# Load order of the first tiles, two norms and TensorE's dummy matmuls in the prologue of a two-graph attention kernel

### What does this kernel compute?

```python
# x: (16, 512, 384) f32, adj: (16, 512, 512) f32; 12 heads of 32
h = relu(layernorm(x))
q, k, v = h @ Wq + bq, h @ Wk + bk, h @ Wv + bv          # split in heads
s = q @ k.T / sqrt(32) + beta * adj                      # per head
p = softmax(where(adj > 0, s, -9e15))
x = x + p @ v
h = relu(layernorm(x))
for layer in range(2):
    a = softmax(h @ h.T / sqrt(384)) * adj
    a = a / (a.sum(-1) + 1e-10)
    ctx = (a above diag) @ (h @ Wl.T + bl) + diag(a) * (h @ Ws.T + bs) + (a below diag) @ (h @ Wr.T + br)
    h = relu(layernorm(ctx) * g + b)
x = x + h
```

### What was edited?

ScalarE's queue loads x tiles 1 and 3 first, then the two constants; SyncE's loads x tiles 0 and 2, then the first columns of WQ and of WK (WK's were on ScalarE's queue). In VectorE's order the norm of tile 1 comes ahead of the moments of tiles 2 and 3, and that of tile 3 ahead of the low half of WQ. ScalarE scales the constants behind the fourth turned tile. TensorE does 0, 2, 7 and 3 dummy matmuls ahead of turned tiles 0 to 3 and 4 ahead of the first projection, now before the wait for the bank; each raises the semaphore that nobody waits for.

```diff
--- before.py
+++ after.py
@@ -83,7 +83,7 @@
 AHEAD = 2
 EXP_AHEAD = 0
 
-WARM_FIRST, WARM_BETWEEN = 12, 1
+WARM_FIRST, WARM_TURNS, WARM_FOLD = 12, (0, 2, 7, 3), 4
 
 
 
@@ -100,10 +100,10 @@
         SLOTS[kind, b, first + k] = slot
 
 
-put("co", 0, -26.8)
+put("co", 0, -24.2)
 put("la", 0, -323.5, -156.6, -124.3, -115.7, 46.5, 48.2, 50.5, 54.3, 68.7, 69.4, 71.2, 71.2, 89.8, 91.1, 96.2,
     105.2)
-put("lb", 0, -127.7, -103.2, -88.9, -49.1, 52.3, 52.5, 52.5, 55.1, 69.3, 69.7, 72.6, 74.4, 91.6, 94.9, 97.3, 111)
+put("lb", 0, -127.7, -125.1, -88.9, -78.2, 52.3, 52.5, 52.5, 55.1, 69.3, 69.7, 72.6, 74.4, 91.6, 94.9, 97.3, 111)
 put("h1", 0, -79.7, -60.2, -40.8, -25.3)
 put("wm", 0, -71.6, -48.7)
 put("wm", 0, 7.3, 21.6, 23.8, 35.3, 35.3, 54.6, first=3)
@@ -456,12 +456,14 @@
                 return last
 
             def piece(kind, b, k):
+                if (kind, b) == ("h1", 0):
+                    warm(WARM_TURNS[k])
+                elif (kind, b, k) == ("qk", 0, 0):
+                    warm(WARM_FOLD)
                 dst = take_bank(kind, b, k)
                 if kind in ("h1", "xt"):
 
                     norm = LN1 if kind == "h1" else LN2 if k < T else CTX
-                    if (kind, b) == ("h1", 0) and k:
-                        warm(WARM_BETWEEN)
                     pe.wait_ge(ln_out[norm], T * b + k % T + 1)
                     last = turn(dst, lambda c: xn[:, k % T, nodes(c)], range(C))
                 elif kind == "qk":
@@ -573,9 +575,9 @@
             def warm(count):
 
                 for _ in range(count):
-                    last = nc.tensor.matmul(ps[:, SCORE_BANKS[0], :], tri[:, 0, 0, :],
-                                            tri[:, :, :, :].rearrange("p s a q -> p (s a q)"), start=True, stop=True)
-                last.then_inc(warmed, 1)
+                    nc.tensor.matmul(ps[:, SCORE_BANKS[0], :], tri[:, 0, 0, :],
+                                     tri[:, :, :, :].rearrange("p s a q -> p (s a q)"),
+                                     start=True, stop=True).then_inc(warmed, 1)
 
             pe.wait_ge(tri_made, 2)
             warm(WARM_FIRST)
@@ -691,11 +693,10 @@
                 nc.scalar.activation(w16[:, j, :, 0, of], staged(j)[:, :, of], ACT.Copy, scale=W_SCALE).then_inc(
                     mix_hi[0] if j in MIX_WEIGHTS else w_hi[j], 1)
 
+            for t in range(1, T, 2):
+                nc.scalar.dma_start(x_res[:, 0, t, :], by_tile(x, 0)[:, t, :]).then_inc(x_loaded[t], 16)
             nc.scalar.dma_start(col_t[:, :, :], cols).then_inc(const_dma, 16)
             nc.scalar.dma_start(beta_t[:, 0:1], beta).then_inc(const_dma, 16)
-            nc.scalar.dma_start(x_res[:, 0, T - 1, :], by_tile(x, 0)[:, T - 1, :]).then_inc(x_loaded[T - 1], 16)
-            nc.scalar.dma_start(staged(WK)[:, :, FIRST], weight_source(WK)[:, :, FIRST]).then_inc(
-                w_loaded[stage_of(WK)], 16)
             for n in SLOT_RANGE:
                 if 0 <= n + EXP_AHEAD < B * UNITS:
                     exps(*divmod(n + EXP_AHEAD, UNITS))
@@ -1060,9 +1061,10 @@
                 wait_both(sp_q, fin, POOL_SUMS, T, b, t)
                 sp_q.dma_start(by_tile(out, b)[:, t, :], x_res[:, b, t, :]).then_inc(stored, 16)
 
-            for t in range(T - 1):
+            for t in range(0, T, 2):
                 sp_q.dma_start(x_res[:, 0, t, :], by_tile(x, 0)[:, t, :]).then_inc(x_loaded[t], 16)
-            sp_q.dma_start(staged(WQ)[:, :, FIRST], weight_source(WQ)[:, :, FIRST]).then_inc(w_loaded[stage_of(WQ)], 16)
+            for j in (WQ, WK):
+                sp_q.dma_start(staged(j)[:, :, FIRST], weight_source(j)[:, :, FIRST]).then_inc(w_loaded[stage_of(j)], 16)
             sp_q.dma_start(staged(WV), weight_source(WV)).then_inc(wv_loaded, 16)
             load_mask(0, 0)
             for j in (WQ, WK):
```

### What did one profiled run look like?

The page is one execution under the profiler, slowest core; times in us unless marked ns, Lnnn a source line. Parts: engine busy times, 40 slices in busy tenths (PEclk is TensorE's granted clock), DMA queues, the critical chain, the costliest instruction groups (busy, mean ns, idle before and its releaser), DMA issues.

```text
span 305.8 us, 7236 instructions; the slowest of 8 cores (301.8 to 305.8 us)
## 1 busy us (share of the span) xinstructions
PE 286.7 (94%) x2566; PEld 190.8 (62%) x2566; DVE 247.0 (81%) x686; ACT 180.8 (59%) x433; POOL 143.6 (47%) x190
## 2 busy tenths in 40 slices
PE   6499999999999999999999999999989989999990
PEld 2274666656577775767777676776755656666650
DVE  2837899978888885798989798869787699958796
ACT  1433999999989783479647784865624361215510
POOL 4599670271593658125223214616286122631563
PEclk9669999999999999999999999999999999999996
DMA  6990002037536990040000000040010000000002
GB/s 148 295 294 19 1 6 76 2 113 197 161 105 188 278 210 6 3 133 4 5 0 2 0 3 1 2 115 24 32 48 29 0 0 2 0 3 1 2 0 103
DMA packets 13795, 20.00 MB, mean 65 GB/s; under 512 B 1344, under 2 KB 10816, under 8 KB 13632
## 3 DMA queue, kind: packets, MB, share of 16 engines
q1 hardware_dynamic: 12352, 18.09, 20.3%
q10 hardware_dynamic: 1408, 1.45, 1.8%
HBM read 16.39 MB, written 3.15 MB: 64 GB/s over the span
## 4 chain that ended last, share of the span: by engine, by line
PE 82%; DVE 11%; DMA 2%; issue 2%; POOL 1%; ACT 1%; SPq 0%; DVEq 0%; ACTq 0%
PE ps L449 31%; PE ps L455 20%; PE ps L532 10%; PE ps L492 7%; PE ps L505 6%; PE ps L560 3%; PE ps L547 3%; DMA x_res<-in_x 2%; DVE ln_st L762 1%; PE ps L498 1%; DVE u_sb L851 1%; DVE xn L908 1%; DVE xn L778 1%; DVE xn L781 1%; DVE sp L721 1%
## 5 line engine op out<-in xcount | busy, mean ns | idle before, releaser
L449 PE MATMUL ps<-w,ht 128*128 128x384 f16 x432 | 75.9, 326 | 0.0
L601 ACT ACTIVATE sp<-sp,neg_max 128x512 f32<-128x512 f32 x96 | 69.0, 720 | 6.2 <-DVE neg_max L721 6.1
L721 DVE CUSTOM_DVE_ANT_0 sp<-ps,maskb 128x512 f32<-128x512 f32 x96 | 64.5, 685 | 8.2 <-PE ps L547 4.9
L613 ACT ACTIVATE pt<-ps 128x512 f32<-128x512 f32 x81 | 47.9, 592 | 17.9 <-PE ps L455 16.5
L449 PEld LDWEIGHTS ps<-w,ht 128*128 128x128 f16 x432 | 42.1, 98 | 25.8 <-DVE ht L812 0.3
L455 PE MATMUL ps<-ident,sp 128*128 128x128 f32 x384 | 57.1, 276 | 0.7 <-issue 0.5
L455 PEld LDWEIGHTS ps<-ident,sp 128*128 128x128 f32 x384 | 44.6, 141 | 13.0 <-issue 6.6
L989 POOL TENSOR_TENSOR h<-hf,h 128x384 f16<-128x384 f32 x32 | 30.1, 949 | 46.2 <-ACT h L676 46.1
L1002 POOL TENSOR_TENSOR x_res<-x_res,o_n 128x128 f32<-128x128 f32 x24 | 11.8, 496 | 51.2 <-DVE o_n L841 51.0
L449 PE MATMUL ps<-h_t,w 128*128 128x512 f16 (+1 forms) x135 | 27.4, 365 | 1.0 <-DVE h_t L812 1.0
L532 PE MATMUL ps<-h,wt 128*128 128x384 f16 x144 | 26.7, 326 | 0.0
(11 more groups left out here) (94 smaller groups left out, 491.9 us busy)
## 6 DMA issues: line engine op xcount, KB each, us to landing
u_sb<-in_weights SPq DMA_DIRECT2D x4, 576.0 KB, 9.1
adj_mix<-in_adj SPq DMA_DIRECT2D x2, 1024.0 KB, 7.3
row_t<-in_rows SPq DMA_DIRECT2D x1, 1920.0 KB, 17.4
adj_mix<-in_weights SPq DMA_DIRECT2D x3, 576.0 KB, 5.1
q_pack<-heads SPq DMA_DIRECT2D x12, 128.0 KB, 5.2
k_pack<-heads SPq DMA_DIRECT2D x12, 128.0 KB, 3.6
out<-x_res SPq DMA_DIRECT2D x8, 192.0 KB, 1.9
maskb<-in_adj SPq DMA_DIRECT2D x4, 256.0 KB, 10.1
```

The costliest lines, as they stand in the source:

```text
L449: last = nc.tensor.matmul(dst, left(c, a), right(c, b), start=(n == 0), stop=(n == len(terms) - 1))
L601: nc.scalar.activation(sp[:, r, :], sp[:, r, :], ACT.Exp, bias=neg_max[:, n:n + 1], scale=-1.0, accum_out=z_att[:, n:n + 1]).then_inc(expe ...
L613: nc.scalar.activation(pt[:, (UNITS * i + n) % PT_RING, :], ps[:, TURN_BANKS[n % 2], :], ACT.Copy).then_inc(pt_ready[0], 1)
L721: nc.vector.tensor_tensor_reduce(sp[:, r, :], ps[:, bank, :], maskb[:, t, :], -SCORE_SCALE, BIG, ALU.add, ALU.min, neg_max[:, n:n + 1]).th ...
```

### How fast was the old version?

| | us |
|---|---|
| median of 3 timed runs | 306.69 (305.04 to 306.90) |
| the profiled execution, its own time | 307.64 |
| its span on core 1, the slowest (mean granted clock 0.974) | 305.8 |
| its span on core 3, the fastest (mean granted clock 0.992) | 301.8 |
| TensorE busy on that core | 286.7 (94%) |
| VectorE / ScalarE / GpSimd busy | 247.0 (81%) / 180.8 (59%) / 143.6 (47%) |
| share of the chain that ended last: TensorE / VectorE / DMA | 82% / 11% / 2% |

### What happened to the run time?

New time over old: 0.9945, so faster.

The changed kernel takes 305.07 us (median of 18 runs, 303.79 the lowest), against 307.20 for the kernel before, run beside it. The ratio is 0.9945, with a 95% interval of 0.9925 to 0.9964: about 1.7 us gained, where 4.3 were forecast. The direction is right, the size is not, and 305.07 is just inside the upper bound of 305.2; but the gain is 0.55%, where one of over 1% had been given the chance 0.74.

A forecast was written before the change was run, and what follows sets the result against it. Load and norm order was taken to pace the first 16 us, then TensorE (94% busy) to limit. From 306.7, 4.0 for the gap and some 0.3 for an earlier start came off: 302.4 us, range 300.8 to 305.2.

The forecast's parts named there:

- the earlier second norm: Prologue, VectorE: the second norm, taken before the last two tiles' statistics, helps close TensorE's 2.33 us gap before turned tile two.
- the clock would stay up on every core: First projection matmuls: no half clock; core 3, which kept its clock, did 45 in 4.13 us, core 1 in 6.38.
- seven dummies would fit: TensorE's prologue: seven dummies last at most about 2.7 us, roughly until the first bank is emptied and third norm done.
- near 7 us: VectorE's prologue: when the second norm can end after the change; before, it ran behind the third x tile at 9.79.
- The slower outcome: Prologue: late WQ and WK, a held-back second turned tile, delaying dummies, a core dropping its clock: 307.5 us; no separate chance.
- the new order of loads and norms: Prologue: every x tile first or second on a queue, second norm before the last two tiles' statistics; norm ends near 7 us.
- the term of 4.0 us: Whole span: slowest cores pay about 4 us for the prologue gap, from core 3's span 301.8 against 305.8.
- The 0.3 us for an earlier start: Start of the kernel: some 0.3 us gained by an earlier start, beyond the 4.0 us.
- this wait was there: Prologue, core 3: v matmuls at 17.28 already waited for GpSimd's split of Wv, whose load doesn't come earlier.
- all cores to behave as core 3: Whole kernel: every core would act as core 3, which idled 1.45 us at the gap and had a span of 301.8.

### Why the gain was real and less than half of the forecast

**Main cause of the gain: TensorE no longer drops to half clock in the prologue, and the late ends of the cores that did are gone.** Before, on the slowest core, TensorE sat idle for 2.33 us ahead of the second turned tile, its granted clock fell from 1.00 (2.4 GHz) to 0.50 (1.2 GHz), and 45 projection matmuls took 6.38 us. Changed, the longest such idle time on the slowest core is 0.52 us (1.14 on any of the eight), the clock stays at 1.00, and they take 4.12 us. Over all runs 117 of 384 core executions of the kernel before had a mean clock below 0.9895 (called low from here on) and none of 136 of the changed one. 44 of the 384 had a mean of 0.985 or less and ended at 305.4 us (median), where cores without a low clock ended at 302.1; the 28 of 48 runs that held such a core took 307.27 us, the 20 others 305.29. With the dummies alone, loads and norms left as they were, none of 80 had a low clock, and the kernel took 305.31 us (0.9969 of the kernel before, 0.9937 to 1.0000): that the dummies keep the clock is shown, that they gain time by themselves is likely. The Trainium skill, page "TensorE: Matmul & The Clock Gate", section "Part 1: The HAM clock gate", has the same two levels, with an idle or cold array at 1.2 GHz; the trace agrees, 0.50 and 1.00 being the only settled levels that its stretches show.

**The earlier tiles have a share in it.** With the changed loads and norms but only the first twelve dummies, 52 of 80 core executions had a low clock, more than before, and still the kernel took 0.9960 of the kernel before (0.9931 to 0.9989); the 20 cores at 0.985 or less ended at 303.85 us instead of 305.4. With the old single dummies ahead of the tiles as well, 25 of 80 had a low clock, only one of them at 0.985 or less, and the ratio was 0.9979 (0.9947 to 1.0011). These intervals and the whole change's (0.9925 to 0.9964) overlap, so how the gain divides between the dummies and the earlier tiles is open.

**Right: the place and the mechanism.** The forecast said that the earlier second norm and the dummies would close the gap, that the clock would stay up on every core and that seven dummies would fit (at most 2.7 us were allowed, they took 1.67). All of that is in the trace; only the second norm ended later than the "near 7 us" forecast, at 7.94 us on core 0. The slower outcome that it named, 307.5 us with a core that still drops its clock, did not come: no core dropped it.

**Right in part: the loads.** That the new order of loads and norms makes the tiles ready earlier holds for the turned tiles (the second at 7.92 to 8.68 us over the eight cores instead of 9.59 to 10.39). But the order of the queues is hardly what does it: with the old queue order and the new norms and dummies that tile came at 7.75 to 9.00 us, and the kernel took 305.01 us (0.9956 of the kernel before).

**Wrong: the size, above all the term of 4.0 us.** It was the end of the slowest core less that of the fastest in one profiled execution, 305.8 - 301.8. Over many runs the slowest core ended at 304.75 us (median of 48 runs of the kernel before) and at 303.2 with the change: 1.55 us. Of the missing 2.45 us, 1.05 lie in where the slowest core stood before and 1.4 in where it ended after. The whole forecast was 306.69 - 4.0 - 0.3 = 302.4 us; 305.07 was measured. The 2.7 us between them are accounted for:

1. The 4.0 us were read from one profiled execution and taken off another number. The own time of that execution was 307.64 us, 1.84 above its slowest core. Taken off its own time, the sum would have been 303.64. Taking it off the median of the other runs, 306.69, made it 0.95 us too low. That execution was unusual, too: six of its eight cores had a low clock, where 48 later runs had 117 of 384, about two and a half of eight. In the two of those runs in which no core had one, the unchanged kernel took 304.83 us, some 1.6 us below the mean of all 48, 306.4. By these two runs alone that is an estimate of what keeping the clock can give.
2. The 0.3 us for an earlier start did not reach the slowest core. The fastest core of the changed kernel did end 1.0 us before the best one of the kernel before (300.8 against 301.8), but on the slowest the v matmuls (the projection of V) waited 0.80 us for GpSimd's split of WV into its two halves, and the first score came at 24.64 us, against 23.80 on the best core before. The forecast saw that this wait was there and still booked the gain, with no row behind it.
3. The best core was taken for all: the forecast expected "all cores to behave as core 3", which was the fastest of eight with 301.8 us. The metric is the slowest. With the clock up everywhere, the cores of the changed kernel still end between 300.8 and 303.3 us in the profiled execution, and over 17 runs the median of the slowest is 303.2. From 301.8 to 303.3 is 1.5 us, the largest term; 0.95 + 0.3 + 1.5 is 2.75, and the other 0.07 is the time above the slowest core, 1.77 instead of 1.84.

**What still holds the slowest core.** Most of the spread is there when the prologue ends: the first masked scores lie 2.3 us apart, and on each core of the changed kernel the end follows them by 277.3 to 278.7 us. The 1.4 us by which that differs are not explained; by them core 0 ends last, though core 2 has the latest score.

| core | first x tile taken up | GpSimd starts on WV | projections start | first score | span |
|---|---|---|---|---|---|
| 4 | 3.52 | 10.88 | 12.68 | 23.48 | 300.8 |
| 1 | 3.78 | 10.78 | 12.19 | 22.99 | 301.3 |
| 7 | 3.89 | 11.19 | 12.29 | 23.10 | 301.3 |
| 3 | 3.89 | 12.17 | 12.33 | 23.65 | 302.1 |
| 6 | 4.41 | 12.73 | 12.80 | 24.20 | 302.6 |
| 5 | 4.76 | 13.26 | 13.16 | 24.74 | 302.7 |
| 2 | 4.98 | 10.87 | 14.51 | 25.32 | 303.0 |
| 0 | 4.81 | 13.16 | 13.21 | 24.64 | 303.3 |

Two ways lead to a late score. Where WV lands late, GpSimd's split ends late and the v matmuls wait for it. Core 0, GpSimd:

```profile
13.16 1.16 POOL L949 TENSOR_SCALAR u_sb<-u_sb 128x1152 f32<-128x1152 f32 x1 [2.69 <-DMA u_sb<-in_weights]
14.38 1.15 POOL L951 CAST w<-u_sb 128x1152 f16<-128x1152 f32 x1
15.62 2.37 POOL L953 TENSOR_TENSOR w<-u_sb,w 128x1152 f16<-128x1152 f32 x1
```

GpSimd sat idle for 2.69 us for the load, and TensorE 0.80 us for GpSimd. Where the x tiles are late and WV is early, GpSimd's split falls on VectorE's low halves of WQ and WK. Core 2, VectorE and then GpSimd:

```profile
11.07 1.50 DVE L920 SCALAR_TENSOR_TENSOR w<-pt,w 128x384 f16<-128x384 f32 x1
12.49 0.55 DVE L813 SCALAR_TENSOR_TENSOR h_t<-ps,h_t 128x384 f16<-128x384 f32 x1
12.96 1.02 DVE L920 SCALAR_TENSOR_TENSOR w<-pt,w 128x384 f16<-128x384 f32 x1
```

```profile
10.87 1.29 POOL L949 TENSOR_SCALAR u_sb<-u_sb 128x1152 f32<-128x1152 f32 x1 [0.23 <-DMA u_sb<-in_weights]
12.23 1.34 POOL L951 CAST w<-u_sb 128x1152 f16<-128x1152 f32 x1
```

The low halves, 0.55 us on core 1, take 1.50 and 1.02 here, and each ends about 0.4 us after one of GpSimd's instructions does. The Trainium skill, page "SBUF — State Buffer", section "Who interferes with whom", says that a VectorE instruction with two inputs in SBUF contends with a GpSimd instruction that reads SBUF, and one with at most one such input, outside the two-port modes, does not. The trace agrees on both: the low halves read two tiles of SBUF, while L813, which splits a turned tile and reads one of its two inputs from PSUM, keeps its 0.55 us beside the same GpSimd work. Which of the two gives way differs: on core 1 a low half that began at 10.80 us, 0.02 behind GpSimd's first step, kept its 0.55 us, and GpSimd's step took 1.58 us instead of the 1.16 on core 0. The 1.4 us lost there on core 2 (0.95 and 0.47 over 0.55) stand behind its late start at 14.51.

How far each of these could bring the slowest core down is not settled. With the two small constants behind the weights GpSimd started on WV by 11.74 us on every core, and the kernel took 304.43 us (0.9934 of the kernel before, 0.9905 to 0.9963), though ScalarE now waited for these constants and the v matmuls 0.46 to 1.27 us behind it; with a mask tile ahead of WV it took 305.42 (0.9967, 0.9940 to 0.9995). Both lie on the side that the landing of WV asks for, but their intervals overlap each other's and the changed kernel's. That the first x tile sets the order of the spans is read from the table and was not tried by itself; with the old queue order it came at 3.32 to 3.88 us and the time was not clearly another (0.9956, 0.9929 to 0.9983).

### What carries over to other kernels?

Where the metric is the slowest of several cores, the best core of one execution shows what a cure does for a core, not what it does for the maximum: take the spread among the cores that don't have the disease as well, and subtract a saving only from the run in which it was read. Idle time of TensorE in a prologue costs twice, once as the wait and again as half clock under the real work behind it, and a few dummies placed ahead of the waits take the second cost away without making anything ready earlier. Once that is gone, look at which load the next engine waits for: here GpSimd's split of one weight.

### What did the runs show of the hardware?

- Two transfers of 3 KB and 0.5 KB, cut into a small piece per partition, went with a stretch of low transfer rate near the start. With them leading ScalarE's queue, the eight cores read 95 to 199 GB/s at 3 to 5 us; behind two x tiles there, 124 to 243 at 5 to 7 us and 103 to 127 on three cores at 7 to 9 us; behind the large weights on SyncE's queue, 192 to 245 and 259 to 279 in these two stretches. There no low rate followed them: 244 to 338 at 13 to 15 us. So they are not shown to be the only cause.
- What goes with half clock depends on how long it lasts: in the kernel before, cores with a mean granted clock of 0.986 to 0.989 ended 0.8 us after those without a low one, cores at 0.985 and below 3.3 us. Late tiles are a part of this: with the tiles of the changed kernel, cores at 0.985 and below ended 2.2 us after the others (303.85 against 301.65).
- The idle time after which the clock fell was not one number: with the first twelve dummies only, one core idled 0.77, 0.78 and 0.39 us ahead of the later tiles and the projections and its clock was 0.50 at 13 to 15 us, and another of the same execution idled 1.30, 0.84 and 0.39 us and kept 1.00.
- The same program gave cores that ended 300.7 to 304.0 us in 17 runs with no low clock in any of them: about 1%. In the profiled one 2.3 of the 2.5 us between its cores were there at the first score, behind first x tiles that landed at 3.5 to 5.0 us and a WV at 10.8 to 13.3 us.
